# Four rows in flight for the gate and for the final sum, and table pieces ahead of the last batch's tokens

## The chip, the cores and the metric

The kernel runs on one core of one Trainium2 chip. The metric is the device time of one execution in microseconds (us); less is better.

## The reference, cut to what matters

One transformer block on 8 sequences of 512 tokens with 512 features (4096 tokens): attention, then a layer of eight experts of which each token uses two. The second half, in which all edits lie, computes:

```python
h = layernorm(x) * (1 + cb) + sb            # x: the residual after attention
logits = clip(h @ gate_w.T, -50, 50)        # 8 experts
top_w, top_idx = top_k(logits, 2); rw = softmax(top_w)
deltas = softmax(expert_atom_weights) @ atoms
weighted = deltas * sigmoid(importance)     # per expert: 4096 values
rows, cols = mask_idx // 512, mask_idx % 512
vals = einsum('tk,tks->ts', rw, weighted[top_idx])
contrib = segment_sum((h[:, cols] * vals).T, rows, 512)
x = x + gb * (h @ W.T + contrib.T)
```

The kernel builds one dense 512x512 matrix for each expert (W plus that expert's scattered values), sorts the tokens by expert, multiplies, and sums each token's two results by their weights.

## The kernel before, in words

Each engine has a program of its own; they meet at semaphores alone, and within an engine (and within the queue of DMAs that an engine issues) everything runs in the order written. `need(engine, name, n)` is a wait for a count. So the order of the lines in `build` is the schedule; nothing is planned by a cost model.

Three stages follow the attention.

**The gate stage.** Two jobs share it. The first makes the expert matrices: 16 pieces (k = 0 to 3, n = 0 to 3; piece number 4k + n) of 512 KB are read from `table_d` into four buffers `tab` (`table_piece`, L429, on SyncE's queue); the dense weight is added by GpSimd for n = 0 and 2 (`dense`, L679) and by VectorE for n = 1 and 3 (`add_dense`, L1757); ScalarE writes the rounded high part (`high_weights`, L883); VectorE writes the rest (`low_weights`, L1761), which frees the buffer. The second job is the gate: 32 token tiles of 128 rows are read from `h_d` into four buffers `hrow` (`load_row`, L432), turned by TensorE into a PSUM bank (`turn`, L1269), copied by ScalarE to `hT` (`turned`, L888), multiplied by the gate weights (`logits`, L1277), and VectorE takes the best two of each group of four tiles (`best_two`, L1774). There are two banks and two buffers `hT`, so TensorE turns tile t + 1 and then computes the logits of tile t. ScalarE's order is: high part of a piece, then two tiles, 16 times over. The last batch's tokens (tiles 28 to 31) are still being normalised in this stage (`normalise_x`, `newton_x`, `modulate`) and go to `h_d` by the DMA at L691, on which SyncE waits (L444 and L461).

**The expert stage.** After the routing (ranks, places, lists of rows) 78 blocks of 128 rows run: GpSimd gathers a block's rows with an indirect DMA (`pick`, L695, four buffers), TensorE turns them (`turn_rows`, L1311), ScalarE and VectorE split them into two parts (`high_rows`, `low_rows`), TensorE multiplies (`expert`, L1320), ScalarE copies out (`result_of`), SyncE stores to `pair_d` (`store_result`). The blocks are two halves of 39, and while the second half runs, the tiles of the first half's tokens are finished: `fetch` (L700, two indirect DMAs for a tile, put between two picks on GpSimd's queue), `weigh` and `add_token` on VectorE (four operations for a tile), `load_x1` and `store_y` on SyncE's queue. `fetch` of tile t waits until tile t - 2 is finished.

**The tail.** When all results are stored, the last 16 tiles are fetched and finished in the same way, with TensorE idle.

Of the last stage's buffers each has two: `ct` (gathered rows), `xt` (residual rows), `yt` (results).

Of the kernel before, what the change touches and what calls it, by code (L numbers as in the profile page):

```python
# [10 lines left out]
ALU = mybir.AluOpType  # L11
# [57 lines left out]
def build(nc, x, wd, wuq, wuk, wuv, wqr, wo, gate, w, atoms, eaw, imp, idx_col, idx_row, c, wmod, consts, out):  # L69
    ctx = ExitStack()  # L70
    with ctx:
# [20 lines left out]
        def take(n):  # L92
# [47 lines left out]
        hT = con[:, 0:2 * KT * P].rearrange("p (u k n) -> p u k n", u=2, k=KT)  # L140
# [78 lines left out]
             s_mm s_clip e32 e_hi e_lo e_lo_pool v_mm esum esum_step lcol rl_1 rl a_hi a_lo o_mm o_add x1g x1_dve x1 x1_out ch0 ch1 w_in ew_f  # L219
             ew_f_pool scaled ew_hi ew_lo bnx chx rootx newtonx normx modrow_in hm hm_dve h_out turned hT_ev lg_mm lg_cl top g_d g_e hots  # L220
             ranked totals gates ch2 hot_ab idx_mm idx exp_of t_hi t_lo e_mm o_ev weighed y passed""".split()
# [33 lines left out]
        pair_slot = [[sem(f"pair_in{a}{n}") for n in range(2)] for a in range(2)]  # L255
        x_slot = [sem(f"xt_in{n}") for n in range(2)]
        y_slot = [sem(f"y_out{n}") for n in range(2)]
# [19 lines left out]
        ct = [[work[:, (2 * a + n) * D:(2 * a + n + 1) * D] for n in range(2)] for a in range(2)]  # L277
        xt = [work[:, (8 + n) * D:(9 + n) * D] for n in range(2)]
        yt = [work[:, (10 + n) * D:(11 + n) * D] for n in range(2)]
# [18 lines left out]
        def _(sp):  # L298
# [156 lines left out]
            for t in range(4, 8):  # L455
                load_row(t)
            for k in range(1, KT):
                for n in range(4):

                    need(sp, "ew_lo", (k - 1) * 4 + (n + 5))  # L460
                    table_piece(k, n)  # L461
                    for t in range(2):
                        at = 8 + 2 * ((k - 1) * 4 + n) + t
                        if at == (B - 1) * NT:
                            sp.wait_ge(s["h_out"], 16 * B)
                        load_row(at)
# [9 lines left out]
            def load_x1(t):  # L476

                if t >= 2:
                    need(sp, "y", t - 1)
                sp.dma_start(xt[t % 2], x1_tile[t]).then_inc(x_slot[t % 2], 16)  # L480
# [5 lines left out]
            def store_y(t):  # L486
                need(sp, "y", t + 1)
                sp.dma_start(out_tile[t], yt[t % 2]).then_inc(y_slot[t % 2], 16)
# [5 lines left out]
            load_x1(0)  # L494
            load_x1(1)
            for j in range(NBLK):
                store_result(j)
                t = combined_after(j)
                if t is not None:
                    store_y(t)  # L500
                    load_x1(t + 2)
                    if t % NT == NT - 1:
                        load_gate(t // NT + 2)
            for t in range((NBLK - NB - START - 2) // 2, TILES):
                store_y(t)
                if t + 2 < TILES:
                    load_x1(t + 2)
                if t % NT == NT - 1 and t // NT + 2 < B:
                    load_gate(t // NT + 2)
            for n in range(2):  # L510
# [1472 lines left out]
```

## Time and profile before

| | us |
|---|---|
| median of 3 runs (2069.36 to 2077.66) | 2073.92 |
| profiled execution | 2073.12 |
| its span in the trace | 2071.3 |
| gate stage, first logits to last | 1593.9 to 1693.4 |
| routing | 1693.4 to 1721.3 |
| expert stage | 1721.3 to 1997.5 |
| tail | 1997.5 to 2071.3 |

Over the span TensorE (PE) is busy 88%, VectorE (DVE) 67%, GpSimd (POOL) 49%, ScalarE (ACT) 47%. A share over the whole span says little here, since the edits lie in its last quarter: what counts is, stage by stage, which engine or queue is waited for.

### The profile page before, as it was taken

The page shows a single profiled execution, that of the slowest core. Times are in us where ns is not written, and L with a number is a line of the kernel's source. Part 1 is how long each engine was busy: PE and PEld are TensorE (multiplying, and loading weights), DVE is VectorE, ACT ScalarE, POOL GpSimd, SP SyncE. Part 2 cuts the span into 40 slices and gives each one's busy share as a digit, 9 for nine tenths or more (in the row PEclk, how much of TensorE's full clock was granted, in tenths as well). Part 3 has the DMA queues.
Part 4 walks back from the last instruction along what each step waited for, and adds up shares of the span by engine and source line. Part 5 has one row for each costly group of instructions (what it writes and reads, how often), then busy time and mean ns, then how long its engine had stood idle before and what let it go on. Part 6 is the DMA issues. An engine that isn't in the chain of part 4 may idle for free.

```text
span 2071.3 us, 27513 instructions
## 1 busy us (share of the span) xinstructions
PE 1829.6 (88%) x8914; PEld 1510.8 (73%) x8914; DVE 1396.4 (67%) x2529; ACT 977.5 (47%) x1623; POOL 1011.3 (49%) x1124
## 2 busy tenths in 40 slices
PE   6889999999999999999999998999997589999850
PEld 6567777777778777777877787787886577887640
DVE  2556667877787787788768777877776766224446
ACT  1145555555556555655645555564564332333210
POOL 0034434574567467456745755673565302234434
PEclk9999999999999999999999999999997558999985
DMA  6546433123214322422422242232316433557877
GB/s 184 191 127 198 130 111 112 62 92 137 82 62 137 100 74 73 157 82 62 137 79 96 68 153 76 77 99 80 113 62 213 157 112 118 167 172 246 267 244 251
DMA packets 130027, 267.21 MB, mean 129 GB/s; under 512 B 15449, under 2 KB 40665, under 8 KB 129753
## 3 DMA queue, kind: packets, MB, share of 16 engines
q1 hardware_dynamic: 107648, 205.02, 29.9%
q0 software_dynamic: 22240, 60.44, 9.9%
q8 instruction: 76, 1.25, 0.2%
q14 instruction: 63, 0.51, 0.1%
HBM read 198.63 MB, written 66.79 MB: 128 GB/s over the span
## 4 chain that ended last, share of the span: by engine, by line
PE 49%; DVE 24%; issue 9%; ACT 7%; POOL 5%; DMA 5%; DVEq 0%; SPq 0%; POOLq 0%; PEldq 0%; ACTq 0%
PE ps L926 12%; PE ps L928 11%; PE ps L927 11%; DVE small L1468 3%; PE ps L1065 3%; ACT arena L727 3%; DVE arena L1474 3%; DVE turning L1444 2%; DVE work L1502 2%; ACT arena L771 2%; PE ps L1282 2%; PE ps L1099 2%; DMA work<-pair_d,small 2%; DMA work<-h_d,small 2%; PE ps L1317 1%
## 5 line engine op out<-in xcount | busy, mean ns | idle before, releaser
L926 PE MATMUL ps<-arena 128*128 128x512 f32 (+1 forms) x1280 | 503.5, 393 | 55.7 <-DVE arena L1455 17.4
L927 PE MATMUL ps<-arena 128*128 128x512 f32 (+1 forms) x1280 | 482.0, 377 | 0.0
L928 PE MATMUL ps<-arena 128*128 128x512 f32 (+1 forms) x1280 | 481.5, 376 | 0.0
L563 POOL TENSOR_TENSOR arena<-small,arena 128x512 fp32r<-128x512 f32 x192 | 260.6, 1357 | 342.7 <-ACT small L773 342.7
L771 ACT ACTIVATE arena<-small 128x512 fp32r<-128x512 f32 x320 | 201.8, 631 | 449.9 <-DVE small L1468 448.3
L926 PEld LDWEIGHTS ps<-arena 128*128 128x128 f32 x1280 | 247.8, 194 | 126.2 <-issue 45.1
L928 PEld LDWEIGHTS ps<-arena 128*128 128x128 f32 x1280 | 246.6, 193 | 44.2
L1468 DVE SCALAR_TENSOR_TENSOR small<-ps,con 128x512 f32<-128x512 f32 x320 | 218.7, 683 | 88.2 <-PE ps L1065 88.2
L927 PEld LDWEIGHTS ps<-arena 128*128 128x128 f32 x1280 | 247.9, 194 | 40.1 <-issue 3.6
L727 ACT ACTIVATE arena<-ps 128x512 fp32r<-128x512 f32 x292 | 171.5, 590 | 184.1 <-PE ps L928 104.9
L1065 PE MATMUL ps<-arena 128*128 128x512 f32 (+1 forms) x768 | 216.0, 363 | 0.0
L773 ACT ACTIVATE small<-small 128x512 f32<-128x512 f32 x320 | 202.3, 632 | 10.2
L779 ACT ACTIVATE ps<-ps,ratio 128x512 f32<-128x512 f32 x256 | 163.1, 653 | 26.4 <-PE ps L928 15.1
L559 POOL TENSOR_TENSOR turning<-turning 128x512 f32<-128x512 f32 x64 | 99.9, 1561 | 136.8 <-DVE turning L1444 136.8
L1502 DVE SCALAR_TENSOR_TENSOR work<-ps,rl,work 128x512 f32<-128x512 f32 x224 | 161.4, 741 | 2.3 <-PE ps L928 2.1
L1455 DVE TENSOR_TENSOR arena<-ps,arena 128x512 fp32r<-128x512 f32 x128 | 88.1, 689 | 101.5 <-ACT arena L727 101.3
L1065 PEld LDWEIGHTS ps<-arena 128*128 128x128 f32 x768 | 140.5, 195 | 21.8
L698 POOL DMA_INDIRECT work<-h_d,small x78 | 74.6, 957 | 150.8 <-PE ps L1317 99.6
L1474 DVE TENSOR_TENSOR arena<-small,arena 128x512 fp32r<-128x512 f32 x128 | 144.5, 1129 | 0.0
L926 PE MATMUL ps<-arena,h1r 128*128 x312 | 131.3, 421 | 4.2 <-issue 2.7
L1889 DVE TENSOR_TENSOR h1r<-ps,h1r 128x512 fp32r<-128x512 f32 x78 | 53.7, 689 | 116.3 <-ACT h1r L908 116.2
L913 ACT ACTIVATE small<-ps 128x512 f32<-128x512 f32 x78 | 46.6, 598 | 177.1 <-PE ps L928 177.1
(234 smaller groups left out, 3514.1 us busy)
## 6 DMA issues: line engine op xcount, KB each, us to landing
arena<-head_o SPq DMA_DIRECT2D x56, 1024.0 KB, 4.9
hw<-head_w SPq DMA_DIRECT2D x64, 512.0 KB, 3.6
pair_d<-small SPq DMA_DIRECT2D x78, 256.0 KB, 2.3
work<-in_x SPq DMA_DIRECT2D x8, 1024.0 KB, 6.3
head_o<-arena SPq DMA_DIRECT2D x8, 1024.0 KB, 4.3
table_d<-zeros SPq DMA_DIRECT2D x4, 2048.0 KB, 11.6
work<-in_x POOLq DMA_DIRECT2D x8, 1024.0 KB, 6.7
x_d<-work SPq DMA_DIRECT2D x8, 1024.0 KB, 6.8
```

The lines of the kernel that those rows point to most:

```text
L563: pool.tensor_tensor(prob[:, g, 1, :], expo[:, g, :], prob[:, g, 0, :].bitcast(F32), ALU.subtract).then_inc(s["e_lo_pool"], 1)
L727: act.activation(dst, src, ACT.Copy).then_inc(s[done], 1)
L771: act.activation(prob[:, g, 0, :], clipped[:, g, :], ACT.Exp, scale=SCALE).then_inc(s["e_hi"], 1)
L773: act.activation(expo[:, g, :], clipped[:, g, :], ACT.Exp, scale=SCALE).then_inc(s["e32"], 1)
L779: act.activation(OP[t % 2], OP[t % 2], ACT.Copy, scale=ratio[:, u, t // 2, t % 2:t % 2 + 1]).then_inc(s["scaled"], 1)
L926: pe.matmul(o, wgt(0), act_(0), start=first, stop=False, skip_group_check=held)
L927: pe.matmul(o, wgt(1), act_(0), start=False, stop=False, skip_group_check=held)
L928: return pe.matmul(o, wgt(0), act_(1), start=False, stop=last, skip_group_check=held)
L1065: mm = pe.matmul(o, kr[:, k, keys], qs[:, u, 2, :, q0:q0 + n], start=False, stop=(k == 1))
L1468: V.scalar_tensor_tensor(out=clipped[:, g, :].rearrange("p (h n) -> p h n", n=n), in0=SB[(u + g) % 2].rearrange("p (h n) -> p h n", n=n), ...
L1474: V.tensor_tensor(prob[:, g, 1, :], expo[:, g, :], prob[:, g, 0, :].bitcast(F32), ALU.subtract).then_inc(s["e_lo"], 1)
L1502: V.scalar_tensor_tensor(out=acc[:, t, :], in0=OP[n % 2], scalar=by, in1=acc[:, t, :], op0=ALU.mult, op1=ALU.add).then_inc(s["o_add"], 1)
```

## The change

In the gate stage `hT` moves from the memory of the attention's constants to the buffers `turning` (four tiles), TensorE uses four PSUM banks and turns three tiles ahead of the logits instead of one. SyncE no longer loads rows 4 to 7 before the loop: a table piece comes first, then the rows of four tiles further on (4 + 2m and 5 + 2m behind piece m + 4, where rows 8 + 2m and 9 + 2m stood), and the last batch's four rows come after all pieces. GpSimd adds to the pieces of k = 1 before the Newton steps and to those of k = 2 before `modulate`; VectorE puts `best_two(2)`, `best_two(3)` and `table_tile(2)` ahead of the last batch's normalisation. In the final sum the gathered rows get four buffers, residual rows and results three, and one semaphore of a slot counts both gathers of a tile. Three semaphores for chains inside VectorE are dropped in favour of one.

```diff
@@ -137,7 +137,7 @@
         wrows = small[:, 0:KT * D].rearrange("p (k n) -> p k n", k=KT)
-        hT = con[:, 0:2 * KT * P].rearrange("p (u k n) -> p u k n", u=2, k=KT)
+        hT = turning[:, :, :].rearrange("p u (k n) -> p u k n", k=KT)
         zeros = sb("zeros", [P, P])[:, :]
@@ -252,9 +252,9 @@
         o_slot = [sem(f"o_out{n}") for n in range(4)]
-        pair_slot = [[sem(f"pair_in{a}{n}") for n in range(2)] for a in range(2)]
-        x_slot = [sem(f"xt_in{n}") for n in range(2)]
-        y_slot = [sem(f"y_out{n}") for n in range(2)]
+        pair_slot = [sem(f"pair_in{n}") for n in range(4)]
+        x_slot = [sem(f"xt_in{n}") for n in range(3)]
+        y_slot = [sem(f"y_out{n}") for n in range(3)]
         gb_slot = [sem(f"gb_in{n}") for n in range(2)]
@@ -274,9 +274,9 @@
         result = [small[:, n * D:(n + 1) * D] for n in range(4)]
-        ct = [[work[:, (2 * a + n) * D:(2 * a + n + 1) * D] for n in range(2)] for a in range(2)]
-        xt = [work[:, (8 + n) * D:(9 + n) * D] for n in range(2)]
-        yt = [work[:, (10 + n) * D:(11 + n) * D] for n in range(2)]
+        ct = [[work[:, (8 * a + n) * D:(8 * a + n + 1) * D] for n in range(4)] for a in range(2)]
+        xt = [turning[:, n, :] for n in range(3)]
+        yt = [turning[:, 3, :], con[:, 0:D], con[:, D:2 * D]]
@@ -452,18 +452,16 @@
             store_x1(B - 1)
-            for t in range(4, 8):
-                load_row(t)
             for k in range(1, KT):
...
                     for t in range(2):
-                        at = 8 + 2 * ((k - 1) * 4 + n) + t
-                        if at == (B - 1) * NT:
-                            sp.wait_ge(s["h_out"], 16 * B)
-                        load_row(at)
+                        load_row(4 + 2 * ((k - 1) * 4 + n) + t)
+            sp.wait_ge(s["h_out"], 16 * B)
+            for t in range((B - 1) * NT, TILES):
+                load_row(t)
@@ -475,9 +473,9 @@
             def load_x1(t):
-                if t >= 2:
-                    need(sp, "y", t - 1)
-                sp.dma_start(xt[t % 2], x1_tile[t]).then_inc(x_slot[t % 2], 16)
+                if t >= 3:
+                    need(sp, "y", t - 2)
+                sp.dma_start(xt[t % 3], x1_tile[t]).then_inc(x_slot[t % 3], 16)
             def store_result(j):
@@ -485,30 +483,31 @@
             def store_y(t):
                 need(sp, "y", t + 1)
-                sp.dma_start(out_tile[t], yt[t % 2]).then_inc(y_slot[t % 2], 16)
+                sp.dma_start(out_tile[t], yt[t % 3]).then_inc(y_slot[t % 3], 16)
...
             load_gate(1)
-            load_x1(0)
-            load_x1(1)
+            need(sp, "lg_mm", TILES)
+            for t in range(3):
+                load_x1(t)
             for j in range(NBLK):
...
                     store_y(t)
-                    load_x1(t + 2)
+                    load_x1(t + 3)
                     if t % NT == NT - 1:
...
                 store_y(t)
-                if t + 2 < TILES:
-                    load_x1(t + 2)
+                if t + 3 < TILES:
+                    load_x1(t + 3)
                 if t % NT == NT - 1 and t // NT + 2 < B:
                     load_gate(t // NT + 2)
-            for n in range(2):
-                sp.wait_ge(y_slot[n], 16 * (TILES // 2) + 1)
+            for n in range(3):
+                sp.wait_ge(y_slot[n], 16 * ((TILES - n + 2) // 3) + 1)
             sp.wait_ge(s["x1_out"], 16 * B)
@@ -683,13 +682,13 @@
             dense(0)
+            dense(1)
             newton_x(B - 1)
-            dense(1)
+            dense(2)
             modulate(B - 1, range(NT // 2))
...
             pool.dma_start(h_t[B - 1], xres).then_inc(s["h_out"], 16)
-            dense(2)
             dense(3)
             def pick(j):
@@ -698,9 +697,9 @@
             def fetch(t, a):
-                if t >= 2:
-                    need(pool, "y", t - 1)
-                pool.indirect_dma_start(ct[a][t % 2], None, pair_d[t // TH], bass.IndirectOffsetOnAxis(ap=place_i[:, a, t:t + 1], axis=0)).then_inc(pair_slot[a][t % 2], 16)
+                if t >= 4:
+                    need(pool, "y", t - 3)
+                pool.indirect_dma_start(ct[a][t % 4], None, pair_d[t // TH], bass.IndirectOffsetOnAxis(ap=place_i[:, a, t:t + 1], axis=0)).then_inc(pair_slot[t % 4], 16)
@@ -888,9 +887,9 @@
             def turned(t):
                 need(act, "turned", t + 1)
-                if t >= 2:
-                    need(act, "lg_mm", t - 1)
-                act.activation(hT[:, t % 2, :, :], ps[:, t % 2, :].rearrange("p (k n) -> p k n", k=KT), ACT.Copy).then_inc(s["hT_ev"], 1)
+                if t >= 4:
+                    need(act, "lg_mm", t - 3)
+                act.activation(hT[:, t % 4, :, :], ps[:, t % 4, :].rearrange("p (k n) -> p k n", k=KT), ACT.Copy).then_inc(s["hT_ev"], 1)
@@ -1268,10 +1267,10 @@
             def turn(t):
                 pe.wait_ge(row_slot[t % 4], 16 * (t // 4) + 16)
-                if t >= 2:
-                    need(pe, "hT_ev", t - 1)
+                if t >= 4:
+                    need(pe, "hT_ev", t - 3)
                 for k in range(KT):
-                    mm = pe.transpose(ps[:, t % 2, k * P:(k + 1) * P], hrow[:, t % 4, k * P:(k + 1) * P], ident)
+                    mm = pe.transpose(ps[:, t % 4, k * P:(k + 1) * P], hrow[:, t % 4, k * P:(k + 1) * P], ident)
                 mm.then_inc(s["turned"], 1)
             def logits(t):
@@ -1279,13 +1278,15 @@
                 for k in range(KT):
-                    mm = pe.matmul(LG[t // NT % 2][:, t % NT * E:(t % NT + 1) * E], hT[:, t % 2, k, :], gate_sb[:, k, :], start=(k == 0), stop=(k == KT - 1))
+                    mm = pe.matmul(LG[t // NT % 2][:, t % NT * E:(t % NT + 1) * E], hT[:, t % 4, k, :], gate_sb[:, k, :], start=(k == 0), stop=(k == KT - 1))
                 mm.then_inc(s["lg_mm"], 1)
-            turn(0)
+            done(pe, "rl", 2 * back + 1)
+            for t in range(3):
+                turn(t)
             for t in range(TILES):
-                if t + 1 < TILES:
-                    turn(t + 1)
+                if t + 3 < TILES:
+                    turn(t + 3)
                 logits(t)
@@ -1784,7 +1781,6 @@
             countf = fold
-            link = linker(dve, s["ch2"], 0)
             table_tile(0)
@@ -1808,15 +1804,15 @@
             table_tile(1)
+            best_two(2)
+            best_two(3)
+            table_tile(2)
             for t in range(NT):
...
-            best_two(2)
-            best_two(3)
-            table_tile(2)
             best_two(4)
@@ -1891,21 +1887,20 @@
             def weigh(t):
-                u = t % 2
-                dve.wait_ge(pair_slot[0][u], 16 * (t // 2) + 16)
-                dve.wait_ge(y_slot[u], 16 * (t // 2) + 1)
-                V.tensor_scalar(yt[u], ct[0][u], gates2[:, 0, t:t + 1], None, ALU.mult).then_inc(s["weighed"], 1)
-                dve.wait_ge(pair_slot[1][u], 16 * (t // 2) + 16)
+                u = t % 3
+                dve.wait_ge(pair_slot[t % 4], 32 * (t // 4) + 32)
+                dve.wait_ge(y_slot[u], 16 * (t // 3) + 1)
+                V.tensor_scalar(yt[u], ct[0][t % 4], gates2[:, 0, t:t + 1], None, ALU.mult).then_inc(s["weighed"], 1)
                 need(dve, "weighed", 3 * t + 1)
-                V.scalar_tensor_tensor(out=yt[u], in0=ct[1][u], scalar=gates2[:, 1, t:t + 1], in1=yt[u], op0=ALU.mult, op1=ALU.add).then_inc(s["weighed"], 1)
+                V.scalar_tensor_tensor(out=yt[u], in0=ct[1][t % 4], scalar=gates2[:, 1, t:t + 1], in1=yt[u], op0=ALU.mult, op1=ALU.add).then_inc(s["weighed"], 1)
             def add_token(t):
-                u, b = t % 2, t // NT
+                u, b = t % 3, t // NT
                 dve.wait_ge(gb_slot[b % 2], 16 * (b // 2) + 16)
...
                 V.tensor_tensor(yt[u], yt[u], gbrow[:, b % 2, :], ALU.mult).then_inc(s["weighed"], 1)
-                dve.wait_ge(x_slot[u], 16 * (t // 2) + 16)
+                dve.wait_ge(x_slot[u], 16 * (t // 3) + 16)
                 need(dve, "weighed", 3 * t + 3)
...

```

## Rows read from the trace of the kernel before

**Rows 1.** The page: the chain that ended last, share by engine

```profile
PE 49%; DVE 24%; issue 9%; ACT 7%; POOL 5%; DMA 5%; DVEq 0%; SPq 0%; POOLq 0%; PEldq 0%; ACTq 0%
```

**Rows 2.** Windows: busy us of each engine, granted clock, DMA share, GB/s

```profile
1584.00:1586.00 2.00, 0.00 (x0) 0.00 (x0) 2.00 (x2) 0.00 (x0) 2.00 (x2) 0.52 1.04 402
...
1655.00:1693.00 38.00, 37.90 (x183) 37.50 (x184) 24.00 (x51) 22.31 (x22) 4.32 (x2) 0.50 0.43 133
...
1888.10:1991.40 103.30, 90.52 (x417) 70.45 (x416) 50.13 (x78) 29.07 (x52) 48.02 (x50) 0.97 0.85 277
...
2006.06:2066.43 60.37, 0.00 (x0) 0.00 (x0) 39.30 (x60) 0.00 (x0) 29.10 (x28) 0.50 0.81 263
```

**Rows 3.** Waits, 1580 to 1700: who for whom, total us, times, longest

```profile
ACT arena L885 <- POOL work L682: 36.1, 3, 12.7
...
PE ps L1282 <- ACT con L893: 33.4, 3, 12.3
...
SPq L436 <- PE ps L1274: 72.9, 25, 13.0
```

**Rows 4.** The chain that ended last, in order of time: start, us, what

```profile
1624.90 1.87 PE ps L1282 x8
...
1654.97 1.87 PE ps L1282 x8
1656.84 0.95 PE ps L1274 x4
1657.79 1.51 PE ps L1282 x8
```

**Rows 5.** Timeline: low parts of pieces 0 and 1, an add, the last tokens

```profile
1593.39 5.62 DVE L1764 TENSOR_TENSOR arena<-work,arena 128x1024 fp32r<-128x1024 f32 x2 [3.93 <-ACT arena L885]
...
1616.21 1.21 DVE L1759 TENSOR_TENSOR work<-work,small 128x1024 f32<-128x1024 f32 x1
...
1639.66 3.81 DVE L1558 TENSOR_SCALAR work<-work,mvx,rstdx 128x512 f32<-128x512 f32 x4
...
1649.54 0.82 POOL L691 DMA_DIRECT2D h_d<-work  x1 [3.27 <-issue]
```

**Rows 6.** DMA issues, 1585 to 1692: size, median us to landing; then L436 alone

```profile
work<-table_d SPq DMA_DIRECT2D x14, 512.0 KB, 3.7
...
h_d<-work POOLq DMA_DIRECT2D x1, 1024.0 KB, 4.8
...
DMA to landing us min/median/max: 2.5/2.6/8.3
```

**Rows 7.** Lines of the gate stage by count: busy us, mean ns, idle before

```profile
L1764 DVE TENSOR_TENSOR arena<-work,arena 128x1024 fp32r<-128x1024 f32 x16 | 34.2, 2145 | 30.2 <-ACT arena L885 30.2
...
L885 ACT ACTIVATE arena<-work 128x1024 fp32r<-128x1024 f32 x16 | 33.3, 2079 | 37.8 <-POOL work L682 36.1 <-DVE work L1759 1.7
...
L893 ACT ACTIVATE con<-ps 128x512 f32<-128x512 f32 x32 | 18.6, 590 | 23.8 <-PE ps L1274 23.8
```

**Rows 8.** Timeline of TensorE, turns of blocks 50, 51 and 77

```profile
1884.91 0.60 PE L1317 MATMUL ps<-con,work 128*128 128x128 f32 x4
...
1888.10 0.60 PE L1317 MATMUL ps<-con,work 128*128 128x128 f32 x4
...
1991.43 0.60 PE L1317 MATMUL ps<-con,work 128*128 128x128 f32 x4
```

**Rows 9.** Waits of the expert stage, 1723 to 1998

```profile
POOL work L703 <- DVE work L1910: 48.3, 14, 8.2
...
DVE work L1897 <- DMA out<-work: 36.4, 14, 4.0
```

**Rows 10.** Timeline of the tail: VectorE of two tiles, a second gather

```profile
2006.06 0.75 DVE L1900 SCALAR_TENSOR_TENSOR work<-work,small 128x512 f32<-128x512 f32 x1 [1.08 <-DMA work<-pair_d,small]
...
2008.32 0.48 DVE L1897 TENSOR_SCALAR work<-work,small 128x512 f32<-128x512 f32 x1
...
2009.92 1.35 POOL L703 DMA_INDIRECT work<-pair_d,small  x1 [0.30 <-issue]
```

More of the change, by code:

```diff
@@ L218, in build @@
              h1_lo down_mm cq_hi cq_lo ck32 ck_lo ckt_mm ckt_hi ckt_lo kr_t kr_fold kr_hi kr_lo q_mm r_mm q_hi q_lo r_t rot r_hi r_lo
-             s_mm s_clip e32 e_hi e_lo e_lo_pool v_mm esum esum_step lcol rl_1 rl a_hi a_lo o_mm o_add x1g x1_dve x1 x1_out ch0 ch1 w_in ew_f
-             ew_f_pool scaled ew_hi ew_lo bnx chx rootx newtonx normx modrow_in hm hm_dve h_out turned hT_ev lg_mm lg_cl top g_d g_e hots
-             ranked totals gates ch2 hot_ab idx_mm idx exp_of t_hi t_lo e_mm o_ev weighed y passed""".split()
+             s_mm s_clip e32 e_hi e_lo e_lo_pool v_mm esum esum_step lcol rl_1 rl a_hi a_lo o_mm o_add x1g x1_dve x1 x1_out ch0 w_in ew_f
+             ew_f_pool scaled ew_hi ew_lo bnx rootx newtonx normx modrow_in hm hm_dve h_out turned hT_ev lg_mm lg_cl top g_d g_e hots
+             ranked totals gates hot_ab idx_mm idx exp_of t_hi t_lo e_mm o_ev weighed y passed""".split()
         s = {n: sem(n) for n in names}
@@ L1525, in deviation_of @@
             def deviation_of(b):
-                link = linker(dve, s["ch1"], b * K1, apart)
                 need(dve, "bn", b * 2 * NT + NT)
-                apart(dve)
                 for t in range(NT):
@@ L1541, in deviation_x @@
             def deviation_x(b):
-                link = linker(dve, s["chx"], b * K1, apart)
                 need(dve, "bnx", b * 2 * NT + NT)
-                apart(dve)
                 for t in range(NT):
```

## The prediction

> **What bounds the kernel now.** I read the chain of waits first, then windows and waits of each stage, then the timelines. The chain is half TensorE [rows 1], but that is mostly the attention, which no edit touches. The windows of the last quarter show three different limits.
>
> *Gate stage.* TensorE takes 0.95 us to turn a tile and 1.51 for its logits, 2.46 together, at half clock [rows 4]. 32 tiles are 78.7 us; the stage takes 99.5 (1593.9 to 1693.4). The difference is two stalls of 11.0 and 10.1 us: TensorE waits for ScalarE's copy of a tile, and ScalarE stands at the high part of a piece for GpSimd's add (36.1 us in three waits, the first of 12.3 lies ahead of the first logits) [rows 3]. SyncE in turn waits 72.9 us with a row load for a turn [rows 3], and the table pieces stand behind it.
>
> *Expert stage.* A block costs 3.19 us (1884.91 to 1888.10) while TensorE is never late; the next 26, from turn 51 to turn 77, take 103.3 us, 3.97 each [rows 8]. The waits name two causes [rows 9]: GpSimd stands at `fetch` for the tile two before (48.3 us, 14 times), and the picks are queued behind it, so that rows reach TensorE late; VectorE stands at `weigh` for the store of a result (36.4 us, 14 times), and `low_rows` is queued behind it. The DMA engines are at 0.85 and 277 GB/s there [rows 2].
>
> *Tail.* 15 tiles take 60.4 us (2006.06 to 2066.43), 4.02 each, at a DMA share of 0.81 [rows 2]. VectorE needs 2.8 us a tile when nothing is late (2008.32 - 2006.06 is 2.26, plus the 0.5 of the first operation), GpSimd some 2.5 to 3.0 for two gathers (2 x 1.25, the gap of 0.3 included; a slow one takes 1.35) [rows 10]. What holds a tile is the circle through two buffers.
>
> **The change part by part**, against the profiled execution of 2073.1 us (the median of the runs is 0.8 more).
>
> *Four gathered, three residual and result buffers, expert stage.* `fetch` of tile t goes behind pick 45 + 2t, which waits for turn 41 + 2t. Tile t - 4 is finished behind block 39 + 2t, two blocks earlier, so GpSimd no longer stands; before it was tile t - 2, behind block 43 + 2t, two blocks later. `weigh` now waits for a store three tiles back: two blocks, 6.4 us, more than before, against waits of 4.0 at most [rows 9]. Both stalls go. What is late next: TensorE's 3.19 us or the DMA engines. The window's 277 GB/s at 0.85 make 326 GB/s at a full share; its 28.6 MB then take 87.8 us, against 82.9 at TensorE's pace. The two-microsecond window with 402 GB/s at 1.04 [rows 2] shows that more can pass. Bounds: 82.9 us (20 saved) and 97 (6 saved, if only a third of the waits goes). I take 91, that is 3.5 a block, since a queue near its limit is never evenly full: 12 saved.
>
> *The same buffers, tail.* Four tiles of gathers are issued at once. Next limits: 2.8 (VectorE), 2.5 to 3.0 (GpSimd), and DMA: 263 GB/s at 0.81 make 325 at a full share, 15.9 MB take 48.9 us, 3.26 a tile. Bounds 3.0 (15 saved) and 3.8 (3 saved). I take 3.4: 51.0 instead of 60.4, 9.4 saved. The start (results stored, first gather) and the last store stay.
>
> The Trainium skill, "DMA: Bandwidth & Descriptors", section "Measured (HBM→SBUF, 128 partitions, SWDGE, issued from GpSimd)", gives 341 GB/s for transfers of 1 MB and 425 for 16 MB on a core that streams alone. By 341 an estimate would be 84 and 47 us, 7 and 4 better than what I take; the transfers here are of 256 KB, and the rows' 326 is nearer to them.
>
> *Gate stage: does the stall go, or change its name?* The adds of k = 1 and 2 no longer stand behind the Newton steps and the last tokens, so ScalarE is not held, and TensorE is up to three tiles ahead. But rows 4 + 2m and 5 + 2m are now loaded behind low part m, and `turn(t + 3)` is ahead of `logits(t)` on TensorE: logits 1 + 2m cannot run before row 4 + 2m is there. A row load behind low part m lands 0.5 us (issue) + 3.9 later; 3.9 since a piece of 512 KB (3.7) goes just ahead of it [rows 6]; bounds 2.5 and 8.3 from the same row. So I follow the rows:
> - Low part 0 ends at 1596.2 (half of the pair of 5.62) [rows 5]; row 4 at 1600.6; logits 1 end at 1603.1 instead of 1598.2; at 2.46 a tile logits 7 end at 1617.8, before 1613.0. 4.8 lost.
> - VectorE's order is `best_two(1)` (1.1), an add (1.2), low part 4 (2.05): 1622.3 [rows 5, 7]. Row 12 at 1626.7, logits 9 end at 1629.2, logits 15 at 1644.0. Before: 1643.9 (restart at 1624.90, eight tiles). The old stall of 11.0 is gone, and as much is paid for rows.
> - `best_two(3)`, add, low part 8: 1648.4; row 20 at 1652.8; logits 17 at 1655.3, logits 23 at 1670.1. Before: 1674.0 (restart 1654.97). 3.9 ahead.
> - The last tokens are now behind low part 11 (about 1661): 3.8 to normalise, 4.9 to modulate, 0.8 issue of the store, 4.8 landing [rows 5, 6], row 28 at 1678.2. Logits 24 also wait for piece 12, whose add is queued behind that store on GpSimd: 1670.5 + 2.0, high part 2.07, copies 0.6 [rows 7], end at 1676.7. Turn 28 and logits 25 at 1680.7, three more pairs at 2.46 and three logits at 1.51: 1692.6, against 1693.4.
>
> So the stage gains about 1 us, between 8 lost and 11 gained as the landing goes from some 6 to 2.5. The wait of `load_x1` for the last logits, the wait of the first turn for `rl` (there already, since the projections ahead need it) and the dropped semaphores cost nothing: VectorE's one instruction less for a batch lies beside a busy TensorE; without that cover it would be tenths.
>
> Sum: 2073.1 - 1 - 12 - 9.4 = 2050.7, say 2050.
>
> **The rivals.**
> - *Rows come in time* (0.17). For it: plain row landings of 2.6. Then the logits run through from 1593.9, logits 15 end at 1633.3, 10.7 earlier than in my walk, and what follows keeps its spacing: 2040. Against: every row load stands behind a low part, and VectorE waits for logits in between.
> - *The DMA engines give no more* (0.15). For: 0.81 and 0.85 already, and every buffer freed puts more packets beside each other. Then 15 us less is saved: 2066.
> - *The row loads decide, slower than before* (0.06). Each of the four places above pays the landing. With 8.3 in place of 3.9 they lose 4 x 4.4, and the loop low part, row, turn, two tiles' copies, high part, low part of three pieces later is 0.5 + 8.3 + 0.95 + 2.46 + 0.6 + 2.07 + 2.04 = 16.9 for three pieces, 5.6 a piece against TensorE's 4.9: 11 more over 16 pieces. With 28 lost the time is 2078; it decides from 5.4 us over my landing at the four places, or less with the loop. Against: 8.3 is the maximum of 28, the median 2.6.
> - *TensorE's clock rises in the gate stage* (0.05). In the 38 us from 1655 TensorE was busy for 37.90 and the granted clock stayed 0.50, that is 1.2 GHz [rows 2], so I keep half clock. If it did rise, turns and logits halve: some 6 us of the last stretch and a little in each other one, whose pieces (3.3 us of ScalarE each) then bind: 2041. The Trainium skill, "TensorE: Matmul & The Clock Gate", section "What's actually happening", says that throttled is the default and sustained activity releases it; by that rule a stage with fewer stalls should rise, and the row speaks against it.
>
> My forecast, stalls gone in the last two stages and traded in the first, has 0.57.
>
> **How the numbers follow.** 0.5%, about what a measurement of this kernel can tell from no change, is 10 us: faster is below 2063.5. The forecast lies there nearly whole (0.56), with it the first and the last rival (0.22) and a part of the second (0.04): 0.82. Within 0.5%: the rest of the second (0.11), half of the third and the forecast's edge: 0.15. Slower: 0.03. The range goes from 2034 (6 gained in the gate stage, 18 and 14 in the others) to 2066 (gate stage 2 lost, 5 and 4 gained).
>
> **What would show it.** Right: GpSimd's wait at the fetch and VectorE's at the store nearly gone in the expert stage, turns 51 to 77 in about 91 us, the tail's 15 tiles in about 51 with a DMA share over 0.9; in the gate stage ScalarE's 36 us for GpSimd reduced to the first wait, and TensorE idle before turns 4, 12, 20 and 28 for a row's DMA. Wrong: logits 31 ending far from 1693; a DMA share of 0.95 at the old pace; the 3.97 a block unchanged with picks still late.

## The result and the profile after

The changed kernel takes 2031.35 us (median of 4 runs, 2028.12 to 2031.82), the kernel before 2075.41 beside it: a ratio of 0.9779, 95% interval 0.9762 to 0.9797. 2050 was forecast, with a range from 2034 to 2066: faster, as forecast, but by 44 us instead of 23. The profiled execution has a span of 2030.0 us, against 2071.3: 41.3 less. By stages:

| stage, us | before | forecast | after | gained |
|---|---|---|---|---|
| up to the first logits | 1593.9 | 1593.9 | 1584.5 | 9.4 |
| first to last logits | 99.5 | 98.7 | 102.2 | -2.7 |
| last logits to turn 51 | 194.7 | 194.7 | 194.6 | 0.1 |
| turns 51 to 77 | 103.3 | 91 | 82.9 | 20.4 |
| 15 tiles of the tail | 60.4 | 51.0 | 46.0 | 14.4 |

The stretch between turn 77 and the tail's first tile and what follows the last one give the remaining 0.3 back. The 19 us between forecast and result are made up of 9.4 in the attention, 8.1 in the expert stage and 5.0 in the tail, less 3.5 in the gate stage.

TensorE's turns of blocks 51, 52 and 77 (timeline: start, us; they answer to [rows 8]): no block is late any more.

```profile
1881.30 0.60 PE L1318 MATMUL ps<-con,work 128*128 128x128 f32 x4
...
1884.48 0.60 PE L1318 MATMUL ps<-con,work 128*128 128x128 f32 x4
...
1964.15 0.60 PE L1318 MATMUL ps<-con,work 128*128 128x128 f32 x4
```

The windows of the gate stage, of the same stretches, and of the busiest part of the tail (columns as in [rows 2]: busy us of PE, PEld, DVE, ACT, POOL, granted clock, DMA share, GB/s):

```profile
1592.85:1686.70 93.85, 74.85 (x360) 74.09 (x360) 58.18 (x137) 41.10 (x41) 21.62 (x27) 0.50 0.46 150
...
1881.30:1964.15 82.85, 82.85 (x417) 68.75 (x416) 49.67 (x78) 28.22 (x52) 47.61 (x46) 1.00 0.95 327
...
1979.22:2025.17 45.95, 0.00 (x0) 0.00 (x0) 38.52 (x60) 0.00 (x0) 30.05 (x28) 0.50 0.92 332
...
2000.00:2024.00 24.00, 0.00 (x0) 0.00 (x0) 21.22 (x33) 0.00 (x0) 13.84 (x13) 0.50 0.98 370
```

The first is the gate stage from turn 4 on: TensorE at half clock, as before. In turns 51 to 77 TensorE is busy for 82.85 of 82.85 us with the DMA engines at 0.95 and 327 GB/s, and 370 GB/s pass at 0.98 in the tail.

Waits of the expert stage. GpSimd's 48.3 us at the fetch and VectorE's 36.4 us at the result's store [rows 9] are gone from the list; GpSimd now stands where it should, at a pick whose buffer is still in use:

```profile
POOL work L697 <- PE ps L1318: 120.6, 72, 4.4
```

TensorE in the gate stage (timeline; in brackets what ended the idle time before; to be held against [rows 4]):

```profile
1584.54 1.88 PE L1281 MATMUL ps<-gate_sb,turning 128*128 128x8 f32 x8 [11.47 <-ACT turning L892]
1592.85 1.11 PE L1273 MATMUL ps<-con,h1r 128*128 128x128 f32 x4 [6.44 <-DMA h1r<-h_d]
...
1619.62 1.12 PE L1273 MATMUL ps<-con,h1r 128*128 128x128 f32 x4 [6.97 <-DMA h1r<-h_d]
...
1646.13 1.12 PE L1273 MATMUL ps<-con,h1r 128*128 128x128 f32 x4 [6.71 <-DMA h1r<-h_d]
...
1669.66 1.88 PE L1281 MATMUL ps<-gate_sb,turning 128*128 128x8 f32 x8 [5.23 <-ACT turning L892]
```

The three stalls for ScalarE of before are now one of 11.47 us at the start and one of 5.23 before logits 24; between them stand three for a row's DMA, 6.44, 6.97 and 6.71 us, ahead of turns 4, 12 and 20. The waits of the stage (who for whom: total us, times, longest; [rows 3] before):

```profile
ACT arena L884 <- POOL work L681: 23.5, 2, 11.8
...
PE ps L1273 <- DMA h1r<-h_d: 20.1, 3, 7.0
...
SPq L430 <- DVE arena L1761: 52.0, 12, 11.5
```

SyncE's 72.9 us for a turn are now 52.0 us for a low part: the loads of rows hang on VectorE. ScalarE's wait for GpSimd fell from 36.1 to 23.5 us; beside the first wait one at piece 12 is left, and it ends in the stall before logits 24. Ahead of turn 28, the fourth place that was forecast, no wait for a row is left to see.

### The profile page after: what moved, and what is told of

Its sections match the earlier page's. It is cut to its first block, busy times and chain, and to the rows that moved or that the text cites. A ratio compares the mean times of both kernels' runs of the same rounds, so it can differ in the third digit from the quotient of the medians.

```text
span 2030.0 us, 27428 instructions
## 1 busy us (share of the span) xinstructions
PE 1814.3 (89%) x8914; PEld 1505.3 (74%) x8914; DVE 1389.2 (68%) x2529; ACT 976.3 (48%) x1623; POOL 1018.0 (50%) x1124
## 4 chain that ended last, share of the span: by engine, by line
PE 56%; DVE 22%; issue 7%; ACT 6%; POOL 5%; DMA 2%; PEldq 0%; SPq 0%; DVEq 0%; POOLq 0%; ACTq 0%
PE ps L925 14%; PE ps L927 13%; PE ps L926 13%; PE ps L1064 4%; DVE arena L1475 3%; DVE small L1469 3%; ACT arena L726 3%; PE ps L1098 2%; DVE turning L1445 2%; DVE work L1503 2%; ACT arena L770 2%; PE ps L1318 2%; PE ps L1281 2%; DVE h1r L1565 1%; DVE arena L1456 1%
## 5 line engine op out<-in xcount | busy, mean ns | idle before, releaser
L925 PE MATMUL ps<-arena 128*128 128x512 f32 (+1 forms) x1280 | 502.8, 393 | 53.7 <-DVE arena L1456 17.5
```

Of the source, the lines that this page charges most:

```text
L925: pe.matmul(o, wgt(0), act_(0), start=first, stop=False, skip_group_check=held)
```

## The experiments

Each trace's stretches are read as above: first to last logits, turns 51 to 77, 15 tiles of the tail. The kernel before was timed beside each set; its median was 2073.4 to 2082.8, so ratios are given. Between sets neither measure is exact: e3_rows_early and e8_last_rows have the same time and traces of 2012.6 and 2012.0 us, but ratios 0.4% apart. Differences of a few us are therefore read from the traces, of which there is one for each kernel.

### The counter marks in VectorE's small chains: e1_links, e1b_no_marks

```diff
@@ e1_links, kernel before, deviation_of and deviation_x
-                link = linker(dve, s["ch1"], b * K1, apart)
-                apart(dve)
@@ e1b_no_marks, the same two places
-                link = linker(dve, s["ch1"], b * K1, apart)
+                link = linker(dve, s["ch1"], b * K1)
-                apart(dve)
```

> The kernel before with one edit of the change alone: the waits inside VectorE's two small chains (the inverse root of the variance) use the one common counter, and the counter marks (L242) on VectorE's queue around them are gone. Theory: these marks cost VectorE 1.2 us and 0.3 us in a batch, the whole stays on the path, and this is the 9.3 us by which the changed kernel reached its first logits earlier: about 2066, first logits at about 1584.5. Rival: the 9 us of the attention come from something else or from chance (another granted clock in that execution): no difference beyond the interval.

> As the run before it, but the separate semaphores of the two chains are kept and only the marks (an increment of a counter on VectorE's queue behind each wait) are dropped. Theory (the marks cost the time): the same 9 us as the run with one common counter. Rival (the semaphore matters): no gain, 2075.

Measured: 2065.15 us, ratio 0.9957 (0.9940 to 0.9975), first logits at 1584.35; and 2065.4, ratio 0.9952 (0.9924 to 0.9980), first logits at 1583.52. (e1_links also drops the third linker, `ch2`, which has no marks.) So this part of the change, alone, brings the 9.4 us ahead of the first logits, and it is the marks, not the choice of the semaphore. These two places lie in the attention as well, batch after batch; the text ahead of the prediction says that all edits lie in the second half, and its diff leaves them out. What they cost can be read in a timeline of VectorE (start, us, line, operation). The kernel before, one batch, from the last aggregation of a mean through the chain of three small operations to what is queued behind:

```profile
409.41 0.36 DVE L1531 BATCH_NORM_AGGREGATE mv<-st 128x2 f32<-128x6 f32 x4
409.81 0.26 DVE L1436 TENSOR_SCALAR nr<-mv 128x4 f32<-128x4 f32 x1
410.21 0.67 DVE L1437 TENSOR_SCALAR nr<-nr 128x4 int32<-128x4 int32 x1
411.03 1.09 DVE L1438 TENSOR_SCALAR nr<-nr 128x4 int32<-128x4 int32 x1
412.04 1.60 DVE L1558 TENSOR_SCALAR work<-work,mvx,rstdx 128x512 f32<-128x512 f32 x1
```

The changed kernel:

```profile
409.19 0.36 DVE L1530 BATCH_NORM_AGGREGATE mv<-st 128x2 f32<-128x6 f32 x4
409.58 0.25 DVE L1437 TENSOR_SCALAR nr<-mv 128x4 f32<-128x4 f32 x1
409.87 0.17 DVE L1438 TENSOR_SCALAR nr<-nr 128x4 int32<-128x4 int32 x1
410.07 0.59 DVE L1439 TENSOR_SCALAR nr<-nr 128x4 int32<-128x4 int32 x1
410.58 1.59 DVE L1555 TENSOR_SCALAR work<-work,mvx,rstdx 128x512 f32<-128x512 f32 x1
```

In e1_links, which has nothing else of the change, the same three small operations take 0.25, 0.17 and 0.59 us and the stretch 1.40.

From the aggregation to the next large operation it is 2.63 us before, with two marks in between, and 1.39 after. But a mark by itself costs far less than half of the difference. The other chain of the same batch (`deviation_x`, at 389) also has two marks between, and takes 1.20 us before and 0.97 after: 0.1 us for a mark. What the chain at 409 has besides is GpSimd's work beside it, here in the kernel before and then in the changed one:

```profile
410.11 0.74 POOL L572 TENSOR_TENSOR small<-small 128x256 f32<-128x256 f32 x1
410.81 1.29 POOL L559 TENSOR_TENSOR turning<-turning 128x512 f32<-128x512 f32 x1
...
409.89 0.75 POOL L571 TENSOR_TENSOR small<-small 128x256 f32<-128x256 f32 x1
```

An integer operation of the chain takes 0.17 us when it starts with GpSimd idle, or just ahead of GpSimd's operation. When it starts while one of these two runs, it ends with it: before, the first ends at 410.88 with GpSimd's at 410.86 and the second at 412.12 with GpSimd's at 412.10; in the changed kernel the first starts at 409.87, just ahead of GpSimd's, and only the second is held, to 410.66, with GpSimd's end at 410.64. It is so in each of the six batches from 409 to 1325, in both kernels. So the marks cost some 0.2 us here, and the other us is that the delay puts two operations behind GpSimd's instead of one. That is read from the traces; no run moves GpSimd's operations by themselves.

A batch is 182.66 us before (stores of x1 at 352.92 and 535.60, the next at 718.26) and 181.02 after (352.92, 533.94, 714.96): 1.64 less, of which the two chains make up 1.24 and 0.23. TensorE's clock is not the rest: over the first of these batches (352.92 to 535.60 and to 533.94) the mean granted clock is 0.97 in both kernels. Over six batches the stores gain 11.3 us, and the last stretch before the gate stage gives 2.0 of them back.

### The gate stage's order: e2_old_gate, e3_rows_early

```diff
@@ e2_old_gate, changed kernel: SyncE, GpSimd, VectorE and TensorE as before
+            for t in range(4, 8):
+                load_row(t)
...
-            dense(1)
             newton_x(B - 1)
-            dense(2)
+            dense(1)
...
-                if t + 3 < TILES:
-                    turn(t + 3)
+                if t + 1 < TILES:
+                    turn(t + 1)
@@ e3_rows_early, changed kernel: SyncE's row loads alone
+            for t in range(4, 8):
+                load_row(t)
...
-                        load_row(4 + 2 * ((k - 1) * 4 + n) + t)
+                        at = 8 + 2 * ((k - 1) * 4 + n) + t
+                        if at < (B - 1) * NT:
+                            load_row(at)
```

> The changed kernel with the gate stage's order of before (rows 4 to 7 loaded first, one tile turned ahead, the adds behind the Newton steps and the last tokens, the normalisation ahead of the table pieces of k = 2); the four buffers for turned tiles stay, the final sum and the counters are the changed ones. Theory (the new order trades ScalarE's stalls for row waits and costs 2.7 us net in the trace): 2028 to 2031, gate stage 99 to 100 us from first to last logits. Rival (the new order does gain, and the trace's 102 us is chance or due to something else): 2033 or more.

Measured: 2028.34 us, ratio 0.9773 (0.9754 to 0.9793); the stage takes 98.7 us. Against the changed kernel's 102.2, the reordering of the gate stage as a whole costs some 3 us in the traces and gains nothing: all of the gain is from the other parts. By the ratios the two kernels cannot be told apart (0.9773 and 0.9779, with overlapping intervals). TensorE's stalls are those of before again:

```profile
1614.15 1.88 PE L1283 MATMUL ps<-gate_sb,turning 128*128 128x8 f32 x8 [10.40 <-ACT turning L894]
...
1644.23 1.88 PE L1283 MATMUL ps<-gate_sb,turning 128*128 128x8 f32 x8 [10.08 <-ACT turning L894]
```

> The changed kernel with rows 4 to 7 loaded ahead of the loop and rows 8 + 2m, 9 + 2m behind piece m + 4, as before; the last batch's rows stay behind all pieces. Theory (the three waits of 6 to 7 us before turns 4, 12 and 20 are for the rows, and 10 us of them delay what follows): these waits go, the gate stage shrinks by 6 to 12 us, time 2020 to 2026. Rival (VectorE's order or the last tokens decide the stage anyway): the waits only change their name, 2029 to 2033.

Measured: 2014.19 us, ratio 0.9711 (0.9693 to 0.9729), more than was expected. The stage takes 85.8 us instead of 102.2. TensorE's stalls in its trace:

```profile
1583.28 1.87 PE L1285 MATMUL ps<-gate_sb,turning 128*128 128x8 f32 x8 [11.47 <-ACT turning L896]
1587.33 1.11 PE L1277 MATMUL ps<-con,h1r 128*128 128x128 f32 x4 [2.18 <-DMA h1r<-h_d]
...
1651.97 1.23 PE L1285 MATMUL ps<-gate_sb,turning 128*128 128x8 f32 x5 [7.10 <-ACT turning L896]
```

Of the three waits for a row one of 2.18 us is left, and the tiles behind it, up to logits 23, follow each other at 2.46 us. What remains is at the ends: ScalarE for GpSimd's adds, at the start and at piece 12.

```profile
ACT arena L888 <- POOL work L685: 26.1, 3, 13.7
```

So the rows loaded late were what ate the gain of the new order; the order by itself is worth 13 us (98.7 to 85.8).

### Which of the two circles: e4_fetch_two, e5_two_results, e11_fetch_three

```diff
@@ e4_fetch_two, changed kernel (e11_fetch_three: t >= 3 and t - 2)
-                if t >= 4:
-                    need(pool, "y", t - 3)
+                if t >= 2:
+                    need(pool, "y", t - 1)
@@ e5_two_results, changed kernel: results in two buffers
-                u = t % 3
-                dve.wait_ge(y_slot[u], 16 * (t // 3) + 1)
+                u = t % 2
+                dve.wait_ge(y_slot[u], 16 * (t // 2) + 1)
```

> The changed kernel, but a fetch waits again for the tile two before; the four gather buffers stay, three residual and result buffers stay. Theory A (GpSimd's wait at the fetch, with the picks queued behind it, is most of what the expert stage lost): turns 51 to 77 take 95 to 103 us instead of 83, the tail's 15 tiles 58 to 60 us instead of 46, time 2055 to 2063. Theory B (the wait for a result's store is most of it, and the fetch's wait is cover for it): expert stage 83 to 88 us, time 2040 to 2048.

Measured: 2067.81 us, ratio 0.9944 (0.9921 to 0.9966): 36 us of the 44 are given back (34 by the ratios). The window of turns 51 to 77, and GpSimd's waits in it:

```profile
1880.73:1982.60 101.87, 90.63 (x417) 70.52 (x416) 49.85 (x78) 29.01 (x52) 47.68 (x50) 0.97 0.83 279
...
POOL work L702 <- DVE con L1905: 21.0, 9, 4.4
POOL work L702 <- DVE turning L1905: 13.9, 4, 6.3
```

101.9 us instead of 82.9; the tail's 15 tiles 64.2 instead of 46.0. Theory A, but the tail and the time lie above what it said (60 and 2063 at most).

> The changed kernel with two result buffers instead of three; four gather buffers and three residual buffers stay. Theory A (the fetch's wait was most of it): VectorE waits for the store again, 2 to 4 us in every second block, but a block's low part needs to be late by more than TensorE's work in hand to cost anything: expert stage 83 to 92 us, tail 46 to 52, time 2031 to 2046. Theory B: expert stage near 100 us.

Measured: 2052.57 us, ratio 0.9864 (0.9836 to 0.9891). The expert stage takes 102.3 us here as well, which theory A did not allow; the tail 50.9.

```profile
1880.40:1982.70 102.30, 90.96 (x417) 73.39 (x416) 49.52 (x78) 28.25 (x52) 44.15 (x45) 0.93 0.80 265
...
DVE turning L1893 <- DMA out<-turning: 31.2, 7, 5.4
...
DVE con L1893 <- DMA out<-con: 10.2, 6, 2.6
...
PE ps L925 <- DVE h1r L1885: 11.3, 6, 2.5
...
1886.25:1890.68 4.43, 4.43 (x12) 3.42 (x13) 2.96 (x5) 0.00 (x0) 0.54 (x1) 0.61 0.80 277
```

GpSimd does not stand at a fetch in this trace; VectorE stands for 41.4 us at the stores, 13 times, and the low part of a block is queued behind it. So my question, which of the two waits is "most of it", was wrong: either alone costs the whole 19 to 20 us, and the kernel before, which had both, took no more than either (103.3). They did not add up, and in the expert stage only both together could be removed with profit; in the tail the gather buffers alone brought 60.4 down to 50.9. TensorE waits 11.3 us for low parts here, and it also runs slower behind such a wait: after one of 2.05 us the granted clock is 0.61 from 1886.25 to 1890.68 (last line), and 0.93 over the whole stretch, against 1.00 in the changed kernel. An estimate from these: 14 of the 102 us at half clock cost 7. In e4_fetch_two and in the kernel before TensorE is idle for 11.2 and 12.8 us of the stretch, with a granted clock of 0.97. Why the three totals come out nearly the same is not settled by these runs.

> The changed kernel, but a fetch waits for the tile three before instead of four; everything else as changed. Theory (GpSimd is released by a tile that ends behind block 41 + 2t, at the very block for whose turn the pick ahead has waited, so it stands for 3 to 4 us in two blocks, more than the 1 us it has to spare there): the expert stage costs 5 to 15 us more, 2035 to 2047. Rival (only a wait two blocks behind hurts, since a pick has three blocks in hand): expert stage 83 us, tail 46 to 49, 2030 to 2034.

Measured: 2034.18 us, ratio 0.9810 (0.9791 to 0.9830). The expert stage takes 82.9 us (turns at 1877.06 and 1959.91), the tail 50.2. GpSimd does stand, 17.5 us in all, and it costs nothing there:

```profile
POOL work L702 <- DVE con L1905: 11.1, 7, 1.6
...
POOL work L702 <- DVE turning L1905: 6.4, 4, 1.6
```

The rival was right on the expert stage; the tail came out 1 us above its 49, and the time just above its 2034. Fetching three tiles apart is enough to take the wait off TensorE's path. The fourth buffer is worth 4 us in the tail, where no block's work covers it; in the medians it is 3 us, and the intervals of the two ratios overlap a little.

### What binds the tail now: e6_scalar_first, e10_no_residual

```diff
@@ e6_scalar_first, changed kernel: on ScalarE
+            def first_part(t):
+                act.wait_ge(pair_slot[t % 4], 32 * (t // 4) + 32)
+                act.wait_ge(y_slot[t % 3], 16 * (t // 3) + 1)
+                act.activation(yt[t % 3], ct[0][t % 4], ACT.Copy, scale=gates2[:, 0, t:t + 1]).then_inc(s["first"], 1)
@@ e10_no_residual, e6_scalar_first with
             def load_x1(t):
+                if t >= TH + 3:
+                    return
```

> The changed kernel with the first of the four operations of a tile (the first gathered row times its weight) on ScalarE instead of VectorE. Theory (the tail is now bound by VectorE at 2.78 us a tile, and the DMA engines can pass more than the 325 GB/s worked out from their busy share): the tail's pace goes to GpSimd's 2.5 us or the DMA engines' 2.6 to 2.8, 2 to 5 us saved. Rival (the DMA engines bind the tail): no difference, 2030 to 2032.

Measured: 2031.72 us, ratio 0.9776 (0.9756 to 0.9796): no gain. The tail's 15 tiles take 47.0 us. In its window VectorE has work for 32.01 us of 47, and ScalarE stands for the gathers:

```profile
1976.03:2023.07 47.04, 0.00 (x0) 0.00 (x0) 32.01 (x46) 10.82 (x15) 31.68 (x28) 0.50 0.94 324
...
ACT con L917 <- DMA work<-pair_d,small: 19.8, 8, 3.9
ACT turning L917 <- DMA work<-pair_d,small: 10.0, 4, 2.9
```

The tail is not VectorE's, though the changed kernel's timeline looks like it (the first operations of two tiles in a row, 2.77 us apart):

```profile
2001.48 0.48 DVE L1893 TENSOR_SCALAR con<-work,small 128x512 f32<-128x512 f32 x1
...
2004.25 0.48 DVE L1893 TENSOR_SCALAR turning<-work,small 128x512 f32<-128x512 f32 x1
```

> The changed kernel with the first operation of a tile on ScalarE and, in the last 13 tiles, no load of residual rows (their sum takes what the buffer holds; this part of the computation is left out). Theory (the DMA engines bind the tail, which is why VectorE's lighter load changed nothing): a quarter of the traffic of 13 tiles goes, 47 us become 38 to 42, time 2023 to 2027. Rival (GpSimd's issue of the gathers binds): 46 to 47 us, 2031.

Measured: 2030.24 us, ratio 0.9749 (0.9733 to 0.9766); 44.4 us instead of 47.0, neither the 38 to 42 of the one theory nor the 46 to 47 of the other. The window and waits:

```profile
1986.00:2020.00 34.00, 0.00 (x0) 0.00 (x0) 23.18 (x33) 8.07 (x12) 23.79 (x22) 0.50 0.89 283
...
ACT con L919 <- DMA work<-pair_d,small: 17.7, 7, 4.6
...
POOL work L704 <- issue: 6.4, 21, 0.3
```

The DMA share falls to 0.89 and 283 GB/s. GpSimd issues 22 gathers in these 34 us: 23.8 us and 22 gaps of 0.3 make 30.4, so it is occupied for nine tenths. The two limits lie close together: with a quarter of the traffic gone, 2.96 us a tile remain, of which two gathers' issue is 2.8. That these two limits set the tail's pace is argued, not shown: no run gave the tail a fifth gather buffer, and in the changed kernel GpSimd still stands for 4.3 us at a fetch there.

### Versions that gain more: e7_both, e8_last_rows, e9_tokens_ahead

> The rows of the gate stage loaded early, and the first operation of a tile on ScalarE. Nothing of the two meets: the sum of both, 2010 to 2013.

Measured: 2016.21 us, ratio 0.9697 (0.9676 to 0.9717), above the 2010 to 2013 expected; the edit on ScalarE adds nothing here either, as its own run now says.

```diff
@@ e8_last_rows, e3_rows_early with
             dense(2)
+            dense(3, (0,))
             modulate(B - 1, range(NT // 2))
...
-            for t in range(TILES):
-                if t + 3 < TILES:
+            for t in range(TILES - NT):
+                if t + 3 < TILES - NT:
                     turn(t + 3)
                 logits(t)
+            turn(TILES - NT)
+            for t in range(TILES - NT, TILES):
+                if t + 1 < TILES:
+                    turn(t + 1)
+                logits(t)
@@ e9_tokens_ahead, e8_last_rows with
+            for t in range(NT):
+                normalise_x(B - 1, t)
...
             table_tile(2)
-            for t in range(NT):
-                normalise_x(B - 1, t)
```

> The kernel with the rows loaded early (2014), and GpSimd's add to piece 12 ahead of the last tokens' modulation, and TensorE finishing logits 24 to 27 before it turns tile 28. Theory (what is left of the gate stage's loss is the 7.1 us for which ScalarE stands at piece 12, while the last rows land at 1653.9 in any case): four tiles of logits move ahead of the last rows, last logits 4 to 6 us earlier, 2008 to 2011. Rival (the last tokens come later, since GpSimd adds before it modulates, 2 us): 2013 to 2015.

Measured: 2014.0 us, ratio 0.9672 (0.9656 to 0.9688); the stage takes 84.5 us against 85.8. The stall of 7.1 is gone, but logits 24 and 26 now wait in turn for the best two (1.42) and for piece 13 on VectorE (4.12, by way of ScalarE):

```profile
1647.15 3.55 PE L1286 MATMUL ps<-gate_sb,turning 128*128 128x8 f32 x16 [1.42 <-DVE went L1785]
1654.83 3.58 PE L1286 MATMUL ps<-gate_sb,turning 128*128 128x8 f32 x16 [4.12 <-ACT turning L897]
```

So the rival: the stall largely changed its name, and 1.3 us of the stage are left as gain.

> As the run before it, but VectorE normalises the last tokens ahead of the table pieces of k = 2, and both adds of k = 3 on GpSimd come behind the tokens' store. Theory (the last rows, behind 9.5 us of VectorE's and GpSimd's work and two DMAs, end the stage): the rows land some 10 us earlier, but the table pieces of k = 2 and 3 come later; 3 us better to 3 us worse than the run before. Rival (the pieces decide): ScalarE stands at pieces 9 to 12 and the stage is 5 us longer.

Measured: 2016.66 us, ratio 0.9682 (0.9665 to 0.9698), stage 87.4 us: 2.7 worse than e8_last_rows, within the theory's span and on its bad side. Row 28 landed at 1651.5 instead of 1655.7, 4 us earlier and not 10, and TensorE stood 7.5 us for ScalarE before it.

The best of these, e3_rows_early and e8_last_rows at 2014, beat the changed kernel by 17 us and the kernel before by some 3%.

## Why the prediction was wrong

The direction, the places and the mechanisms in the last two stages were as forecast; the sum of 23 us was half of what came. Two steps failed: a term put at nothing that was 9.4 us, and the size of what the last two stages would gain, 13.1 us too small. The gate stage erred by 3.5 us the other way and hid a part of this. By its own steps:

- *"The dropped semaphores cost nothing: VectorE's one instruction less for a batch lies beside a busy TensorE; without that cover it would be tenths."* Failed, and outright: 9.4 us. e1_links and e1b_no_marks measured them by this edit alone. There was more to drop than I counted: six marks in a batch (one ahead of each chain, one behind each of its two links), on VectorE's in-order queue, between a clip of scores and the next. What they cost is mostly what the delay did, in the chain where two small operations then fell behind GpSimd's. TensorE's busy share of nine tenths gave no cover, most likely since VectorE's clips of the scores stand on the way of its next groups (how the delay travels there was not traced). I had read no row of the attention.
- *Expert stage, 91 us.* The mechanism held: both waits gone, TensorE's pace next. The size failed: 82.9, which was my lower bound of 82.9. Two terms failed. The 28.6 MB were taken over from the window before, but the same 26 blocks now moved 27.1 MB (23 gathers of each kind were issued in the window instead of 25), and at the 326 GB/s of the working that is 83.0 us instead of 87.8. And the allowance "a queue near its limit is never evenly full", 3 us more, was for nothing: 327 GB/s passed at a share of 0.95 and TensorE was never late. Whether more than 327 could pass there, these runs do not show.
- *Tail, 51.0 us.* Measured 46.0. The limit worked out, 48.9 us, lay nearer than the value I took, and with the 15.2 MB that the window really moved, instead of 15.9, it would be 46.9. The same allowance failed, and 332 GB/s at 0.92 passed instead of 325 at 1. The Trainium skill, "DMA: Bandwidth & Descriptors", section "Measured (HBM→SBUF, 128 partitions, SWDGE, issued from GpSimd)", has 341 GB/s for transfers of 1 MB, and the estimate of 47 us by it, which I set aside, came nearer than mine; it too counted 15.9 MB, and the busiest 24 us of the tail passed 370.
- *Gate stage, 1 us gained.* 2.7 lost, inside its bounds. The walk named the right places, but for a wait for row 28. Its times from the first logits were 6.7, 32.8, 58.9 and 84.3 us for turns 4, 12, 20 and 28, measured 8.3, 35.1, 61.6 and 87.1. Most of it comes with the first: a landing of 4.7 instead of 3.9, and low part 0, put at half of the pair of 5.62 at 2.3 us, ended 3.2 us behind the first logits in the kernel before already, and so it does now. The rows were what cost it, as e3_rows_early shows.
- *The bounds.* The range allowed 5 us more than the forecast for the gate stage, 6 for the expert stage and 4.6 for the tail, which adds up to 2035 and not 2034. The expert stage gained 2.4 us more than that, the tail 0.4 more, and the gate stage less. But the range was laid only over these stages, and nothing in it stood for the stretch of 1580 us that the change also touches. Without those 9.4 us the time would have been 2041, inside it.

Of the rivals: *rows come in time* did not come about in the change; with the rows loaded early the stage took 85.8 us in e3_rows_early, 2 less than the 88.0 that this rival gives (98.7 less 10.7). *The DMA engines give no more* fell with 327 GB/s and TensorE at its full pace. *The row loads decide, slower* fell: rows 4, 12 and 20 landed in 4.5 to 4.8 us, not 8.3. *TensorE's clock rises* fell: 0.50 granted in the window from 1592 to 1686, where TensorE was busy four fifths of the time, and in e3_rows_early, where it worked for 57.54 of 57.67 us, it was 0.50 too:

```profile
1587.33:1645.00 57.67, 57.54 (x280) 57.14 (x280) 46.91 (x95) 29.86 (x30) 23.81 (x24) 0.50 0.63 208
```

The Trainium skill, "TensorE: Matmul & The Clock Gate", section "What's actually happening", by which sustained activity releases the throttle, does not describe this stage. The expert stage, behind it, rose to full clock (1.00 in turns 51 to 77).

## What to carry to other kernels

When two waits sit in one loop, do not ask which is the larger: each may hold the whole time by itself, and a buffer added to one then shows nothing until the other has its own, as in the expert stage here. Count how many blocks behind the waiting instruction its releaser stands: two behind cost 19 us here, none behind cost nothing. And price every edit where it runs, above all the small one in a long loop: increments that nobody waits for, on a queue that feeds the busiest engine, were worth 9 us of 44. When a stretch shrinks by more than what was removed from it, look at what another engine does beside it. And when a transfer limit is worked out from a rate, count the bytes of the window that is to come, not of the one that was.

## What the runs showed of the hardware

- Semaphore increments by themselves on VectorE's queue, between dependent small operations, cost some 0.1 us each: 1.20 us with two of them, 0.97 without, where GpSimd did nothing beside them.
- VectorE's integer operations on 128x4, 0.17 us by themselves, took 0.59 to 1.10 us when they started while GpSimd's TENSOR_TENSOR of 128x256 or 128x512 ran, and ended within 0.04 us of its end, in six batches of the kernel before and six of the changed one.
- Behind a wait of 2.05 us TensorE's granted clock was 0.61 over 4.43 us (e5_two_results), while in the gate stage 57.54 busy us of 57.67 left it at 0.50 (e3_rows_early).
- The DMA engines' busy share is a poor measure of what is left: 277 GB/s at 0.85 and 327 at 0.95 in the expert stage, 263 at 0.81 and 370 at 0.98 in the tail. Scaled from the first of each pair to a full share, the tail's 325 GB/s were some 12% below the 370 that passed.
- Of 78 blocks in the changed kernel none but the first two waited for its rows, also not in turns 51 to 77, at a DMA share of 0.95 and with gathers landing after 6.4 us.
- Back-to-back indirect gathers on GpSimd take 0.94 to 1.4 us each with 0.3 between them; two for a tile are 2.8 us, close to the 2.77 of VectorE's operations for a tile, at a pace of the tail of 3.06.
